# The last tiles of a quantised feed-forward are rounded earlier and turned as a pair, and two attentions split their last output between two engines

## What was changed

In the feed-forward, VectorE works out tile 7's scales directly after tile 6's, ahead of the adds of tiles 4 to 7. ScalarE rounds tile 6 after the copy of tile 4 and tile 7 after the copy of tile 5, in each case ahead of the key moves that follow there. TensorE turns tiles 6 and 7 one behind the other and multiplies both afterwards. In the two attentions with a `next_weight` (`ca` and `mc`), VectorE moves the first half of the last group's output and ScalarE the second.

```diff
-        def move_o(g, slot):
+        def move_o(g, slot, halves=(0, 1)):
             act.wait_ge(v_bias_copied, g0 + g + 1)
-            for e in range(2):
+            for e in halves:
...
-                if more and next_weight is not None:
-                    move_o(g, slot)
+                if next_weight is not None:
+                    move_o(g, slot, (0, 1) if more else (1,))
...
-                if next_weight is None or g:
+                if next_weight is None:
                     move_o(g, slot)
+                elif g:
+                    move_o(g, slot, (0,))
...
-        for group in GROUPS:
+        for group in (range(0, 2), range(2, 4), range(4, 6), range(6, 8)):
             for t in group:
                 turn_hidden(t)
             for t in group:
...
-        for a, group in enumerate(GROUPS):
+        for a, group in enumerate(GROUPS[:3]):
             for t in group:
                 quantise_hidden(t, a)
             if a == 0:
                 ahead.move(act, BEFORE[2:])
             for t in group:
                 move_hidden(t)
+
+                if a == 2:
+                    quantise_hidden(t + 2, t - 1)
                 ahead.move(act, DOWN[t])
+        move_hidden(6)
+        move_hidden(7)
...
         pair_of_tiles(3)
-        gain(7)
-        add(4)
-        shift(7)
-        add(5)
-        largest(7)
-        norm.scales(dve, 1, GROUPS[4], 6)
-        add(6)
-        add(7)
+
+        pair_of_tiles(4)
+        for t in range(4, TT):
+            add(t)
```

## The program it belongs to

```python
# layer 0: 1,024 tokens, 256 -> 1,024 -> 256
def act_quant_fake(x):
    scale = 127.0 / clip(max(abs(x), axis=-1), 1e-05)
    return clip(round(x * scale), -128.0, 127.0) / scale
def bitlinear(x, w, b):
    return einsum('btd,hd->bth', act_quant_fake(x), weight_quant_fake(w)) + b
h = layernorm(x, ln1_g, ln1_b)
h = gelu(bitlinear(h, w1, b1))
h = layernorm(h, ln2_g, ln2_b)
x = x + bitlinear(h, w2, b2)

# layer 1, self-attention
def _mha(xq, xkv, Win, bi, Wout, bout, nh):
    q, k, v = (heads of xq @ Win + bi ...)
    probs = softmax(q @ k.T / sqrt(hd))
    return (probs @ v) @ Wout + bout
causal_ctx = _mha(hidden, hidden, ca_Win, ca_bin, ca_Wout, ca_bout, 4)
ctx = ctx * (1.0 - CAUSAL_W) + causal_ctx * CAUSAL_W
meta_ctx = _mha(ctx, ctx, mc_Win, mc_bin, mc_Wout, mc_bout, 4)
ctx = ctx * (1.0 - META_W) + meta_ctx * META_W
return ctx @ Wo + bo
```

## Where the time went without the edit

| what | value |
|---|---|
| median of three runs | 783.64 us |
| the profiled execution | 781.98 us |
| its span | 779.9 us |
| PE busy | 721.9 us, 93% |
| DVE busy | 535.0 us, 69% |
| ACT busy | 404.0 us, 52% |
| POOL busy | 267.9 us, 34% |
| PE share of the chain that ended last | 65% |
| granted TensorE clock | 0.995 of full speed |

### One profiled run, no edit

The page is one execution under the profiler, slowest core; times in us unless marked ns, Lnnn a source line. Parts: engine busy times, 40 slices in busy tenths (PEclk is TensorE's granted clock), DMA queues, the critical chain, the costliest instruction groups (busy, mean ns, idle before and its releaser), DMA issues.

```text
span 779.9 us, 19449 instructions
## 1 busy us (share of the span) xinstructions
PE 721.9 (93%) x7678; PEld 532.3 (68%) x7678; DVE 535.0 (69%) x1195; ACT 404.0 (52%) x1030; POOL 267.9 (34%) x331
## 2 busy tenths in 40 slices
PE   9899999989999999999888999998988889998997
PEld 4788888757777778857755767676455455556997
DVE  6587778734655553689865888886849954348677
ACT  3567766543333333075666777774346654334563
POOL 4556688172211420030025556631013300700351
PEclk9999999999999999999999999999999999999999
DMA  5501113021000201012301111340000000000011
GB/s 172 162 30 42 30 37 129 1 77 39 25 25 26 85 1 55 1 42 72 104 14 37 34 42 42 117 137 1 1 1 2 1 2 2 21 2 2 14 47 54
DMA packets 26050, 33.74 MB, mean 43 GB/s; under 512 B 3809, under 2 KB 17265, under 8 KB 25970
## 3 DMA queue, kind: packets, MB, share of 16 engines
q1 hardware_dynamic: 25970, 32.63, 13.5%
HBM read 31.55 MB, written 1.05 MB: 42 GB/s over the span
## 4 chain that ended last, share of the span: by engine, by line
PE 65%; ACT 15%; DVE 15%; issue 3%; DMA 1%; POOL 0%; SPq 0%; DVEq 0%; ACTq 0%; POOLq 0%
ACT L1p L983 8%; PE psum L1349 6%; PE psum L72 5%; PE psum L73 5%; PE psum L74 5%; PE psum L1320 4%; PE psum L517 3%; PE psum L413 3%; PE psum L895 3%; PE psum L2038 3%; PE psum L885 3%; PE psum L908 2%; PE psum L1334 2%; PE psum L834 2%; PE psum L1375 2%
## 5 line engine op out<-in xcount | busy, mean ns | idle before, releaser
L983 ACT ACTIVATE L0p<-psum,L0nm 128x256 f32<-128x256 f32 x128 | 59.0, 473 | 39.6 <-DVE L0nm L1022 39.6
L983 ACT ACTIVATE L1p<-psum,L1nm 128x256 f32<-128x256 f32 x128 | 59.0, 473 | 32.3 <-DVE L1nm L1022 32.3
L1547 DVE TENSOR_REDUCE a_nm<-psum 128x8 f32<-128x512 f32 x16 | 11.0, 685 | 53.3 <-PE psum L1383 53.3
L1022 DVE TENSOR_REDUCE L1nm<-psum 128x1 f32<-128x256 f32 (+1 forms) x96 | 42.8, 501 | 6.5 <-PE psum L885 6.3
L1022 DVE TENSOR_REDUCE L0nm<-psum 128x1 f32<-128x256 f32 (+1 forms) x96 | 42.8, 501 | 1.4 <-PE psum L885 1.4
L1274 POOL TENSOR_TENSOR a_w_high<-ahead_ctx,ones 128x512 fp32r<-128x512 f32 x7 | 9.1, 1294 | 74.9 <-DMA ahead_ctx<-in_L_attn_pos 74.9
L1349 PEld LDWEIGHTS psum<-ahead_ctx,a_xp 128*128 128x128 f32 x256 | 29.2, 192 | 6.3 <-issue 3.2
L895 PE MATMUL psum<-identity,L1p 128*128 128x128 f32 x256 | 33.2, 273 | 0.0
L895 PE MATMUL psum<-identity,L0p 128*128 128x128 f32 x256 | 33.2, 273 | 0.0
L2621 DVE SCALAR_TENSOR_TENSOR x_tok<-psum,m_prob,x_tok 128x256 f32<-128x256 f32 x64 | 26.9, 475 | 8.0 <-PE psum L74 8.0
L80 PE MATMUL psum<-ones_bf 128*128 128x512 bf16 x130 | 31.3, 395 | 1.0 <-POOL ones_bf L164 1.0
(11 more groups left out here) (353 smaller groups left out, 2245.8 us busy)
## 6 DMA issues: line engine op xcount, KB each, us to landing
L0ctx<-in_ctx SPq DMA_DIRECT2D x16, 256.0 KB, 2.6
ahead_ctx<-in_ctx SPq DMA_DIRECT2D x16, 256.0 KB, 2.7
L1ctx<-in_ctx SPq DMA_DIRECT2D x16, 256.0 KB, 2.6
ahead_ctx<-in_L_attn_w SPq DMA_DIRECT2D x8, 385.5 KB, 3.0
f_raw<-in_w_t SPq DMA_DIRECT2D x8, 256.0 KB, 3.6
x_tok<-in_x SPq DMA_DIRECT2D x2, 512.0 KB, 4.6
a_wo<-in_L_attn_out_kernel SPq DMA_DIRECT2D x1, 1024.0 KB, 7.0
m_up_raw<-in_L_ffn_W SPq DMA_DIRECT2D x8, 128.0 KB, 2.4
```

The source lines that it names most:

```text
L983: ins = act.activation(probs[slot][:, i, :], c.psum[:, i, 0:NKV], ACT.Exp, bias=neg_max[:, slot, i:i + 1], accum_out=row_sum[:, slot, i:i ...
L1022: dve.tensor_reduce(neg_max[:, n % 2, low:high], c.psum[:, low:high, 0:NKV], AX.X, ALU.max, negate=True).then_inc(max_done, 1)
```

## Timing with the edit

Change in run time: -0.58%.

The changed kernel takes 779.04 us (median of six runs, 775.87 to 783.33), against 783.62 us for the kernel before (six runs). The ratio is 0.9942, with a 95% interval of 0.9918 to 0.9967: 4.5 us faster, and between 2.6 and 6.4.

A forecast was written before the change was run, and what follows sets the result against it. It took the bound to be two stage ends where TensorE waits for small ScalarE and VectorE work. Gains of 2.3 + 1.35 = 3.65 us took 783.64 to 780.0 us, range 777.6 to 782.2.

The forecast's parts named there:

- both places: Feed-forward end and small attentions' ends: TensorE waits there for small ScalarE and VectorE work, so savings reach the kernel's end.
- Feed-forward, 2.3 us forecast: End of the feed-forward: last down product starts near 396.2 us in place of 398.49, a gain of 2.3 us.
- tile 7's scale ready at about 392.0: VectorE, feed-forward end: from 387.65 us, three passes of about 1.27 us and a half-microsecond scale step give it.
- its chain of rounding, keys and two copies: ScalarE from 392.0: rounding tile 7 1.15 us, last keys 0.84, two copies 1.09 each, together 4.2 us, to 396.2.
- The key jobs keep their places: Feed-forward: rounding tile 6 shifts two key jobs' moves about 0.4 us; banks stay free in time for jobs 14 and 15.
- The slower case that I had named: Feed-forward: ScalarE waits for tile 6's scale, key banks free late, TensorE loses over 5 us; kernel 786 us.
- The attentions, 1.35 us forecast: Both small attentions' ends: halves moved side by side, not 1.41 us in a row, end 0.67 us sooner each.

The follow-up runs named there:

- the 23: The kernel before, unchanged, run beside the first four follow-up experiments; median 783.08 us.
- 53 runs of four kernels: All runs of the four timed kernels, fitted with one common slope and one offset per kernel; slope 5.9 us per 0.01 of clock, 0.7 us of spread left.

## Afterwards

### Why the prediction was nearly right, and where it missed

The forecast was 780.0 us, 3.65 us less, in a range of 777.6 to 782.2. Measured were 779.04 us and a ratio of 0.9942 (0.9918 to 0.9967), 4.5 us less. The time lies in the range and the direction is right. I had held a gain within half a per cent the likeliest case (0.54) and a larger one a little less likely (0.43); it came out larger, at 0.58%, though the interval reaches down to 0.33%. So the mechanism held in both places, and the steps that missed are sizes, told below.

**The main cause.** The feed-forward's end waited on a chain that runs VectorE, ScalarE, TensorE, ScalarE, TensorE. Tile 7's scale, the factor by which ScalarE rounds the last of eight tiles, now comes before the adds of tiles 4 and 5, at 391.92 us against 395.16 (times of the trace after are moved back by 2.04 us here and below, since it entered the stage that much later), and the work behind it no longer goes tile by tile. The stage, from the last output moves of the self-attention ahead of it to the first row maximum of the cross-attention behind it, is 2.59 us shorter (100.64 us against 103.23). With the feed-forward's part alone the kernel took 780.32 us, ratio 0.9961 (0.9939 to 0.9984), and the stage was exactly as short. Putting one thing back in the changed kernel shows that each of the three edits carries a part (the distances are from the traces of single runs):

- with tile 7's scale worked out among the adds again, the stage took 104.90 us: no gain, and 1.67 us lost, of which 1.09 were TensorE's slower products at a granted clock of 0.58;
- with tile 6 multiplied before tile 7 is turned, it took 102.27 us: 1.63 us of the gain gone;
- with both roundings behind the last key move, it took 101.60 us: 0.96 us gone.

These losses add up to more than the gain (4.26 + 1.63 + 0.96), so they are not shares of it. With the other two edits in place and the scale late, nothing is gained: ScalarE waits 3.94 us to round tile 7. What each edit would do by itself in the kernel before, no run shows.

**Feed-forward, 2.3 us forecast, 2.66 us measured at the last product: the mechanism right, one term too large.** I had tile 7's scale ready at about 392.0; it was ready at 391.92. I had ScalarE as the chain from there, which it was, without a gap. The mis-sized term was its chain of rounding, keys and two copies: I added the durations of single rows to 4.2 us, and it took 3.88, from 391.95 to the last product at 395.83. The next instruction on ScalarE starts before the one before it is recorded as ended: the rounding starts at 391.95 and lasts 1.15 us, and the key move behind it starts at 393.01, 0.09 us before that end; two copies of 1.09 us took 2.06. The Trainium skill, "ScalarE: Activation LUTs", section "What ACT_TABLE_LOAD costs", says that back-to-back ACTIVATEs overlap by about 93 ns; the trace agrees, with 0.09 us here.

Of the 2.66 us, 0.07 did not reach the next stage. The last add waited some 0.1 us for VectorE, which was still summing up the statistics of five tiles when the last product ended; before, the add came 0.03 us after the product.

**The key jobs keep their places: right, but the delay behind it was under-sized.** I had rounding tile 6 shift the moves of two key jobs by about 0.4 us. The first of them began at 388.74 us in the time of before, where it had begun at 387.53: 1.21 us later, about the length of the rounding; the last of the two ended some 0.2 us later. TensorE still started the last key job, which needs the bank that the first of these moves frees, at 389.93 us, just where it stood. That move had ended some 1.5 us ahead of it before the change, and ends only some 0.4 us ahead of it now. The slower case that I had named, keys lying ready while ScalarE waits for a scale, shows only at the end of a wait of 2.09 us on ScalarE, and cost nothing.

**The attentions, 1.35 us forecast: right in the trace, open in the time.** Moving one half of the output on each of two engines makes each projection start 0.66 us sooner (0.81 us after the moves begin, against 1.47), 1.32 us in all. ScalarE was free for it: in the trace before it did nothing for 4.91 us, up to 659.12. With this part alone the kernel took 782.83 us, ratio 1.0008 (0.9981 to 1.0035), which shows neither a gain nor a loss; at equal granted clock (a line through 53 runs of four kernels, 5.9 us for each 0.01 of clock) it is 1.1 us faster (+-0.5). Its runs had the lower clock, by 0.0022, and whether the edit has a part in that is open.

**The rest of the 4.5 us.** The traces account for 2.59 + 1.32 = 3.9 us, and the runs at equal clock for 3.4 (+-0.6). What is left over is no more than what moves such medians: that of the kernel before is 783.62 us in the six runs and 783.08 in the 23, and the changed kernel's mean clock was higher by 0.0007, worth 0.4 us at that slope. The interval of the ratio, 2.6 to 6.4 us, holds 3.4 and 3.9 as well as the forecast 3.65, so the times don't tell them apart; the feed-forward term 0.3 us short is seen in the traces alone.

### What to carry to other kernels

At the end of a stage, follow the last tile through all engines and ask of each what stands ahead of it in its own list that nobody needs yet: here two adds on VectorE, three key moves on ScalarE and one product on TensorE. With the scale behind the adds again nothing was left of 2.59 us, with the roundings behind the key moves 1.63, with the product ahead of the last turn 0.96. When you sum a chain on one engine from the profile's rows, take start to start and not durations. And when tenths of a per cent are at stake, put the granted clock beside each time: a change of 1 us can't be seen in times that move by 6 us for 0.01 of clock.

### What the runs showed of the hardware

The same short wait may or may not be followed by a lower TensorE clock, and the times spread with the clock. At the end of the first self-attention both traces have the same work and nearly the same pause. Timeline of TensorE and stretches of 4 us, before:

```profile
301.81 0.47 PE L1414 MATMUL psum<-a_pt,a_v 64*64 64x64 f32 x17 [1.80 <-issue]
```

```profile
304.00:308.00 4.00, 4.00 (x22) 3.51 (x22) 2.76 (x6) 0.00 (x0) 0.00 (x0) 1.00 0.00 0
```

and after:

```profile
302.16 0.47 PE L1414 MATMUL psum<-a_pt,a_v 64*64 64x64 f32 x17 [2.05 <-issue]
```

```profile
304.00:308.00 4.00, 4.00 (x13) 3.25 (x13) 3.12 (x7) 0.00 (x0) 0.00 (x0) 0.66 0.00 0
```

Behind 1.80 us of pause the clock stayed at 1.00, and 22 matmuls were done in the 4 us; behind 2.05 us it was 0.66, and 13 were. The length of the pause is not what decides, for with the feed-forward's part alone the same pause of 1.80 us was followed by 0.76:

```profile
301.74 0.46 PE L1414 MATMUL psum<-a_pt,a_v 64*64 64x64 f32 x17 [1.80 <-issue]
```

```profile
304.00:308.00 4.00, 4.00 (x15) 3.29 (x15) 2.70 (x6) 0.00 (x0) 0.00 (x0) 0.76 0.00 0
```

What decides, these traces leave open. Of the 2.04 us by which the trace after enters the feed-forward, 0.35 are there when TensorE resumes (302.16 against 301.81), and 1.69 come behind it, in a part of the kernel that the change doesn't touch. The same shows between the runs: the kernel before took 778.38 and 778.82 us in its two runs at a clock of 1.000, and 784.68 to 787.12 us in its four at 0.989. The Trainium skill, "TensorE: Matmul & The Clock Gate", section "What's actually happening", says that a clock gate, set by how busy TensorE has been, lets only part of the pulses through to the array. One trace agrees: with tile 7's scale worked out among the adds, 0.58 followed upon 1.17 us of TensorE's work in 4 us. The traces above show besides that one and the same order of work can be followed by either clock.
